# Pass 1 of an adjacency stack: the two halves of a block's sums added by VectorE before the tail matmuls, instead of by TensorE within them

### What is the reference?

```python
h = relu(layernorm(x)); Ax = adj @ h          # L0
x = x + 1.0 - 0.1 * h - 0.01 * sum(h * Ax, axis=1, keepdims=True)
h = relu(layernorm(x)); x = x + (adj @ h) @ W1         # L1
h = relu(layernorm(x)); x = x + adj @ (h @ W2) + b2    # L2, computed as (adj @ h) @ W2
h = relu(layernorm(x)); x = x + L3(h, adj)             # masks of adj > 0, attention over them, two GRU cells
```

### What was edited?

`added` lists the positions in pass 1 of the blocks with one layer, all but the last: 0, 1, 3, 4 and 6. For these ScalarE no longer copies the bank with one 128 x 512 copy but crosses half of it with two copies of 64 x 256: the upper sums of the even tiles go to the lower partitions, the lower sums of the odd tiles to the upper ones. VectorE adds the half that did not move to each (two 64 x 256 additions). Tile sums then lie on 64 partitions, even tiles low and odd tiles high. The tail is again four matmuls, now of 64 rows each, by turns on the lower and the upper rows of the array, and even and odd tiles go to banks 6 and 7. On VectorE the additions for the next block stand behind the first of the tallies that follow a tail.

```diff
--- before.py
+++ after.py
@@ -193,6 +193,7 @@
         masked = sem("masked")
         sums_a = sem("sums_a")
         acc_saved = sem("acc_saved")
+        sums_added = sem("sums_added")
         rows_crossed = sem("rows_crossed")
         masks_crossed = sem("masks_crossed")
         rows_folded = sem("rows_folded")
@@ -249,6 +250,13 @@
         def diag_unit(b):
             return b // 2
 
+
+        added = [i for i in range(NB - 1) if blocks[1][i] not in PUT_OFF]
+
+        def tail_by_parity():
+
+            return PS[:, 6:8, 0:IT // 2 * D].rearrange("p h (k d) -> p k h d", d=D)
+
         def first_tail(p):
             return PS[:, 7 - p, 0:IT * D].rearrange("p (t d) -> p t d", d=D)
 
@@ -327,12 +335,26 @@
 
         @block.tensor
         def _(pe):
+            def wait_sums_out(p, i):
+
+                if p == 1 and i in added:
+                    pe.wait_ge(sums_added, added.index(i) + 1)
+                else:
+                    pe.wait_ge(acc_saved, p * NB + i + 1)
+
             def tail12(p, i):
 
 
                 b = blocks[p][i]
-                pe.wait_ge(acc_saved, p * NB + i + 1)
+                wait_sums_out(p, i)
                 pe.wait_ge(tail_taken, p * NB + i)
+                if p == 1 and i in added:
+                    for it in range(IT):
+                        half = (LOW, HIGH)[it % 2]
+                        ins = pe.matmul(tail_by_parity()[:, it // 2, it % 2, :], folded_sums(0)[half, it // 2, :], w2s_sb[half, :],
+                                        start=True, stop=True)
+                    ins.then_inc(tail_ready, 1)
+                    return
                 for it in range(IT):
                     cols = slice(it * P, (it + 1) * P)
                     if p == 0 and b == 0:
@@ -423,7 +445,7 @@
                     i, j = divmod(k, UN)
                     wait_unit(pe, n)
                     if j == 0:
-                        pe.wait_ge(acc_saved, NB + i - 1)
+                        wait_sums_out(*((1, i - 2) if i >= 2 else (0, NB + i - 2)))
                     if b in PUT_OFF:
                         wide_sweep(4 + i % 2, 2, n, j == 0, j == UN - 1).then_inc(used, 1)
                     else:
@@ -637,6 +659,8 @@
                 act.wait_ge(used, p * PER + (i + 1) * UN)
                 if p == 0 and i == 0:
                     nc.scalar.copy(saved[:, 0:2, :], PS[:, 0:2, :]).then_inc(acc_saved, 1)
+                elif p == 1 and i in added:
+                    cross(0, 4 + i % 2, acc_saved)
                 else:
                     nc.scalar.copy(saved[:, 0, :], PS[:, 4 + i % 2, :]).then_inc(acc_saved, 1)
 
@@ -866,7 +890,11 @@
                 t = slice(b * IT, (b + 1) * IT)
                 dve.wait_ge(tail_ready, NB + i + 1)
                 dve.drain()
-                ins = dve.tensor_tensor(X[:, t, :], X[:, t, :], second_tail(1), ALU.add)
+                if i in added:
+                    rows = X[:, t, :].rearrange("p (k h) d -> p k h d", h=2)
+                    ins = dve.tensor_tensor(rows, rows, tail_by_parity(), ALU.add)
+                else:
+                    ins = dve.tensor_tensor(X[:, t, :], X[:, t, :], second_tail(1), ALU.add)
                 if b not in PUT_OFF:
                     ins.then_inc(tail_taken, 1)
                 dve.drain()
@@ -929,6 +957,10 @@
                 dve.tensor_tensor(folded_sums(k)[LOW], by_tile_parity(bank)[LOW, 0], folded_sums(2 + k)[LOW], ALU.add)
                 dve.tensor_tensor(folded_sums(k)[HIGH], by_tile_parity(bank)[HIGH, 1], folded_sums(2 + k)[HIGH], ALU.add)\
                     .then_inc(folded_, 1)
+
+            def add_sums(i):
+                dve.wait_ge(acc_saved, NB + i + 1)
+                fold(0, 4 + i % 2, sums_added)
 
             def fold_rows(b):
                 dve.wait_ge(rows_crossed, b + 1)
@@ -1124,9 +1156,15 @@
                 if n == UN + 1:
                     take_products()
             tail1(NB - 1)
+            add_sums(0)
             for i in range(NB - 1):
                 tail2(i)
-                for n in late_after(i):
+                late = late_after(i)
+                for n in late[0:1]:
+                    tally_unit(n)
+                if i + 1 in added:
+                    add_sums(i + 1)
+                for n in late[1:]:
                     tally_unit(n)
                 if i == 4:
                     count_below()
```

### Where does the old version spend its time?

How to read it: one execution, slowest core, us unless ns; L and a number is a source line. 1 busy time by engine, 2 the same in 40 slices (tenths; PEclk the granted TensorE clock), 3 DMA queues, 4 the chain that set the end, 5 groups by cost and what they waited for, 6 DMA issues and landing times.

```text
span 583.9 us, 6625 instructions
## 1 busy us (share of the span) xinstructions
PE 557.7 (96%) x2346; PEld 249.1 (43%) x2346; DVE 394.0 (67%) x778; ACT 222.9 (38%) x348; POOL 16.0 (3%) x46
## 2 busy tenths in 40 slices
PE   4999998999999999999999999999999999999991
PEld 1235433444344443344335433444545555454550
DVE  5799999991569663659873032747776878768775
ACT  5899748450083830449510000033123231322312
POOL 0000000000000000000000000000020101010100
PEclk9999999999999999999999999999999999999996
DMA  8999897989995006999999992187979879898000
GB/s 310 427 386 417 363 370 284 374 345 430 406 429 223 0 1 255 430 428 429 415 380 430 430 427 121 25 354 283 391 315 382 314 296 380 322 384 323 34 10 10
DMA packets 14102, 180.01 MB, mean 308 GB/s; under 512 B 1648, under 2 KB 1776, under 8 KB 3568
## 3 DMA queue, kind: packets, MB, share of 16 engines
q1 hardware_dynamic: 13680, 178.48, 75.5%
q0 software_dynamic: 384, 1.05, 0.5%
HBM read 178.48 MB, written 1.05 MB: 307 GB/s over the span
## 4 chain that ended last, share of the span: by engine, by line
PE 75%; DVE 15%; ACT 6%; DVEq 1%; issue 1%; DMA 1%; POOL 0%; ACTq 0%
PE PS L381 23%; PE PS L495 19%; PE PS L437 14%; PE PS L508 10%; DVE tally L827 9%; ACT H_buf L621 3%; PE PS L373 2%; PE PS L468 2%; ACT pos L633 1%; PE PS L342 1%; PE PS L345 1%; PE PS L475 1%; DVE tally L825 1%; PE PS L483 1%; DVEq L823 1%
## 5 line engine op out<-in xcount | busy, mean ns | idle before, releaser
L381 PE MATMUL PS<-ring,H_buf 128*128 128x512 f32 x448 | 195.3, 594 | 0.0
L827 DVE SCALAR_TENSOR_TENSOR tally<-ring,tally 128x2048 bf16<-128x2048 f32 x56 | 128.4, 2292 | 4.5
L381 PEld LDWEIGHTS PS<-ring,H_buf 128*128 128x128 f32 x448 | 84.2, 190 | 105.6 <-issue 105.5
L633 ACT ACTIVATE pos<-ring 128x2048 fp32r<-128x2048 f32 x64 | 122.3, 1911 | 5.8 <-DMA ring<-in_at 0.7
L495 PE MATMUL PS<-ring,H_buf 128*64 128x512 f32 x512 | 113.8, 596 | 0.3 <-issue 0.3
L437 PE MATMUL PS<-ring,H_buf 128*64 128x512 f32 x384 | 84.4, 594 | 0.0
L926 DVE TENSOR_SCALAR pos<-ring 128x1024 fp32r<-128x1024 f32 x128 | 79.8, 686 | 5.3 <-issue 3.5
L495 PEld LDWEIGHTS PS<-ring,H_buf 128*64 128x64 f32 x512 | 35.3, 137 | 68.6 <-issue 68.6
L508 PE MATMUL PS<-pos,H3HL 128*128 128x512 f32 x256 | 63.5, 399 | 0.6 <-DVE pos L926 0.6
L508 PEld LDWEIGHTS PS<-pos,H3HL 128*128 128x128 f32 x256 | 46.6, 188 | 18.6 <-issue 7.9
L437 PEld LDWEIGHTS PS<-ring,H_buf 128*64 128x64 f32 x384 | 26.8, 137 | 52.3 <-issue 52.0
(11 more groups left out here) (128 smaller groups left out, 357.0 us busy)
## 6 DMA issues: line engine op xcount, KB each, us to landing
ring<-in_at SPq DMA_DIRECT2D x82, 2048.0 KB, 11.0
ring<-in_at SPq DMA_DIRECT2D x8, 512.0 KB, 8.4
out<-X POOLq DMA_DIRECT2D x8, 128.0 KB, 5.1
W<-in_weights SPq DMA_DIRECT2D x1, 1012.0 KB, 20.8
X<-in_x SPq DMA_DIRECT2D x2, 256.0 KB, 3.2
X<-in_x SPq DMA_DIRECT2D x1, 512.0 KB, 8.7
T<-in_biases SPq DMA_DIRECT2D x1, 225.0 KB, 22.4
```

Of the source, the lines that this page charges most:

```text
L381: ins = pe.matmul(PS[:, bank, :], H_buf[:, u * UC + q, (0, D)[k - 1]:(2 * D, 3 * D)[k - 1]], ring[:, slot, q, :], start=first and q == 0, ...
L633: nc.scalar.activation(pos[:, 0:4, :], ring[:, uses[n][3], h * 4:h * 4 + 4, :], ACT.Sign, accum_out=sgn_col[:, at_ + h:at_ + h + 1]).then_ ...
L827: ins = dve.scalar_tensor_tensor(tally4[:], A, 0.0, tally4[:], ALU.is_gt, ALU.add)
```

### How fast was the old version?

| what | value |
|---|---|
| time, median of 3 runs | 587.25 us (585.87 to 587.89) |
| the profiled execution's own time | 586.03 us |
| its span | 583.9 us |
| TensorE (PE) busy | 557.7 us, 96% |
| VectorE (DVE) busy | 394.0 us, 67% |
| ScalarE (ACT) busy | 222.9 us, 38% |
| pass 1, 218 to 367 us: PE, DVE, ACT busy | 148.68, 75.00, 39.35 us |
| pass 1: share of the DMA engines busy, granted clock | 0.88, 1.00 |
| pass 2, 367 to 584 us: PE, DVE, ACT busy | 203.41, 154.37, 55.76 us |

### What was expected?

TensorE was taken to bound the kernel where the change acts; three tails saving 0.41 us and two saving 0.2 to 0.4 us sum to 1.9 us, with the added work hidden, giving 585.4 us, 80% range 584.0 to 587.3.

### Did it help?

Change in run time: -0.28%.

The changed kernel takes 584.94 us in the median of 20 runs (584.07 to 586.87), the kernel before 586.59 us in 20 runs beside them (585.87 to 588.44). The ratio is 0.9972, 95% interval 0.9964 to 0.998: 1.65 us less, with an interval of 1.2 to 2.1 us. The forecast was 585.4 us, range 584.0 to 587.3.

The account below looks back on a forecast made before the run.

Parts of the forecast that it names:

- TensorE bounds pass 1, and what it saves arrives at the end: Pass 1's chain of waits is matmuls alone, pass 2 is TensorE's until its last block; tail savings should reach the end.
- Three tails among half-width sweeps save 0.41 us each: Pass 1, three one-layer tails between half-width sweeps: from 1.04 us to 0.62 us, 0.41 us saved each.
- Two tails among wide sweeps save 0.2 to 0.4 us each: Pass 1, two tails between wide sweeps: from 0.84 us to 0.43 us, less up to 0.2 us for mixing.
- 0.2 us at most for mixing 64-row matmuls with wide sweeps: Two wide tails: entering and leaving half-width work goes for 0.2 us (1.04 less 0.84), which mixing row halves may cost.
- The sum, 1.9 us: Total TensorE time saved over the five changed tails of pass 1: 1.9 us.
- The likeliest outcome named: Whole kernel faster by over 0.3%, chance 0.50, against 0.43 within and 0.07 slower.
- Passes on different halves overlap, read from tails whose passes alternate between the halves: Put-off blocks' old tails, 16 alternating 64-row passes in 1.04 us: about 0.053 us each, beside 0.105 for 128 rows.
- The added work stays hidden: ScalarE's crossings and VectorE's adds hide under a 3.5 or 7 us unit; tightest adds about 0.9 us early, tally slips 1.7.
- The way to the other side, stalls at two or three tails: Added hop longer than thought: TensorE stalls about 1 us at these tails, late slot delays a load, 589 us; slower 0.07.

### Why was the prediction right, and which steps missed?

**Main cause.** The five tails got shorter because their 8 matmul passes now run two at a time, one on each half of the array's rows: 0.59 us instead of 1.04 or 0.84. With the same passes all on the lower 64 rows a tail took 1.03 us and the kernel 587.01 us (ratio to before 1.0001), against 584.94 us with both halves in use. A pass of 64 rows is not cheaper by itself; the trace has pairs of passes that start 7 ns apart, every 0.111 us, where the old tail started one pass in the same step. The Trainium skill, "TensorEngine Tiling (Array Packing)", section "Key Properties", says that different tiles of the array can load weights and run matmuls in parallel; the runs agree. The Trainium skill, "TensorE: Matmul & The Clock Gate", section "LDWEIGHTS (loading the stationary operand)", says that a weight load takes the time of its columns, whatever its rows. Here a weight load of 128 columns took 0.188 us with 64 rows and 0.192 with 128, and the passes followed each other at 0.112 us with either, which agrees.

**TensorE bounds pass 1, and what it saves arrives at the end: right.** Pass 1 went from 148.36 to 146.94 us with TensorE busy but for 0.5 us of it, and pass 2 stayed at 217 us (217.09 and 217.00). When VectorE's additions were put behind all the tallies, TensorE stood still for 5.0 us, and the kernel took 592.08 us, 7.1 more: the wait in full, and 2.2 us for a slower clock behind it.

**Three tails among half-width sweeps save 0.41 us each: right.** They save 0.44.

**Two tails among wide sweeps save 0.2 to 0.4 us each: this step missed.** They save 0.10 and 0.14 us. The forecast allowed 0.2 us at most for mixing 64-row matmuls with wide sweeps, and the price is 0.33 and 0.30 us. The kernel with all passes on the lower 64 rows shows the price alone, since its tail is 8 passes one at a time, as before: its tail among wide sweeps took 1.03 us instead of 0.84, and the work behind it 20.80 instead of 20.66 us (or 0.88 instead of 0.78). The forecast read its 0.2 us off the old tails' own rows (1.04 less 0.84). The 0.19 us there came, and the term that it left out is the row behind, 0.10 to 0.14 us. Two halves at work save the same 0.43 to 0.45 us here as elsewhere, and 0.10 and 0.14 are left. With the old tail put back at these two places the 20.66 and the 0.78 were back too.

The Trainium skill, "TensorEngine Tiling (Array Packing)", section "Key Properties", says that a change of the tiling mode drains TensorE. The weight loads fit that on both sides of the tail (start us, us; before, then changed):

```profile
254.92 0.19 PEld L342 LDWEIGHTS PS<-W,saved 128*128 128x128 f32 x1 [0.24 <-issue]
```
```profile
255.41 0.52 PEld L354 LDWEIGHTS PS<-W,saved 64*128 64x128 f32 x8 [0.76 <-issue]
256.00 0.30 PEld L403 LDWEIGHTS PS<-ring,H_buf 128*128 128x128 f32 x2
```

The old tail's first load starts together with the last wide pass (254.92 and 254.91), the new one's 0.52 us after it (255.41 and 254.88); the next sweep's first load starts 0.20 us after the start of the tail's last pass instead of 0.056. Among half-width sweeps the old tail had both gaps as well, 0.52 and 0.20 us, so there the price was paid before and after.

**The sum, 1.9 us: somewhat high.** By the chain it is 1.33 for the half-width tails and 0.24 for the wide ones, 1.57 us, and the measured difference of the medians is 1.65 us (interval 1.2 to 2.1). That the forecast of 585.4 us came within 0.5 us of the 584.94 measured is in part luck: it took 1.9 us off a three-run median of 587.25 us, and twenty runs put the kernel before at 586.59, so its start lay 0.7 us too high and its saving 0.2 to 0.3 us too high, and the two partly cancel. The likeliest outcome named, faster by over 0.3% with a chance of 0.50, just didn't come: the gain is 0.28%, with an interval of 0.20 to 0.36.

**Passes on different halves overlap, read from tails whose passes alternate between the halves: right on the overlap, but alternation is not needed.** With two tiles on the lower rows first and the two on the upper ones after, the tail took 0.60 us and the kernel 584.84. Each half has to have work; within four matmuls the order doesn't matter, and how far apart in the program the work of the two halves may stand, no run tells.

**The added work stays hidden: right.** Without VectorE's additions the kernel took 585.15 us, and pass 1 was as long as with them (146.47 against 146.48 us, without the piece at the branch). At the tightest tail they end 0.58 us ahead of TensorE, where the forecast had 0.9, and the tally behind them slips by 2.0 us (1.7 forecast). Between 218 and 400 us the waits of the DMA queue for tallies grew from 13.8 to 19.8 us, but TensorE waited for no load in pass 1.

**The way to the other side, stalls at two or three tails: did not come,** but it was near. With VectorE's additions moved behind the remaining tallies, one of the five tails stalled, and the kernel took 7.1 us more.

### What carries over to other kernels?

Small matmuls that add two halves by contracting over 128 rows can get shorter (here 0.59 us instead of 1.04) if another engine adds the halves while TensorE is busy elsewhere, provided that both halves of the rows get work; check it with all of it on one half. Price the change of the array's shape on the way in and out by the neighbours, and look at the row behind too: next to wide sweeps it ate 0.30 to 0.33 us of a gain of 0.44. And where an engine gets a small job on which TensorE waits, put it ahead of long ones in that engine's order: here such a stall cost its own 5.0 us and 2.2 us more for the slower clock.

### What did the runs show of the hardware that was not expected?

- The order of matmuls on different row halves was of no account within four of them: the halves ran side by side, 7 ns apart in start with alternating tiles and 13 ns with the order low, low, high, high.
- During a wait of 5.0 us in the midst of dense work the granted clock fell from 2.4 to 1.2 GHz, for 6.8 us (298.2 to 305.0), of which 4.6 us were work: 2.2 us on top of the wait.
- Going from wide sweeps to 64-row matmuls and back cost 0.30 to 0.33 us, of which 0.10 to 0.14 stand in the row of the work behind.
- A matmul pass of 64 rows took the same step as one of 128, 0.112 us, as long as only one half of the rows had work.
